# Sixteen images through a convolution, expert and window kernel: a new order of outputs and prologue, and b2 as a two-row pass that opens each PSUM segment

## The diff under test

New order of outputs and prologue, and the bias pass.

- Each segment's PSUM bank is opened by one float32r pass: stationary `pick` (128x112, ones in rows 0 and 32), moving `b2s` (b2's high part in row 0, its low part in row 32), broadcast over the tiles. The transposed gates, the bias product, its copies and its adds are gone.
- The outputs of a group are scaled and stored one image a step instead of three in one step.
- In the prologue the last 4 of the first image's 9 taps are matmuls with diagonal matrices, the signs of the binary weights are made by ScalarE alone and after the first convolution, the low part of `w1` is made by VectorE instead of GpSimd, and PE runs products of zeros at the start and before the first hidden layer.
- ScalarE's first part of the last layer norm moves behind its first two chunks.

```diff
+        def out_images(n, j, g, steady):
+            if not steady and n >= IMAGES:
+                return [(out_group(n, j, g, steady), i) for i in range(GROUP)]
+            if not steady and n < 1 + 2 * GROUP:
+                return []
+            return [(g - 3, 2) if j == 0 else (g - 2, j - 1)]
...
-            for copy in range(3):
-                for t in range(TILES):
-                    row = copy * STACK + t * EXPERTS
-                    sp.dma_start(b2_raw[row:row + EXPERTS, t, :], b2).then_inc(bias_loaded, 16)
+            for row in (0, LOW_ROW):
+                sp.dma_start(b2_raw[row:row + 1, :, :], b2.rearrange("(o e) d -> o e d", o=1)).then_inc(bias_loaded, 16)
...
+            def keep_warm(count):
+                for i in range(count):
+                    mm(yp[1][0:CH, 0:448], warm[:, 0:CH], warm[:, :], start=True, stop=True)
...
+            def first_conv_products(h):
+                r0, r1 = HALF[h][0] * TILE_ROWS, HALF[h][1] * TILE_ROWS
+                for tap in range(FIRST_TAPS, TAPS):
+                    row, col = tap // 3, tap % 3
+                    last = mm(hp[h][0:CH, 0:hwidth(h)].rearrange("c (r w) -> c r w", w=SIDE), diag[:, tap - FIRST_TAPS, :],
+                              xpad[:, row + r0:row + r1, col:col + SIDE], start=(tap == FIRST_TAPS), stop=(tap == TAPS - 1))
+                last.then_inc(conv_rest_ready, 1)
...
-                        for i in range(HALF[h][1] - HALF[h][0]):
+                        tiles = HALF[h][1] - HALF[h][0]
+                        if c == 0:
+                            mm(yp[seg % 2][0:TP, 0:tiles * CH].rearrange("p (t c) -> p t c", c=CH), pick[:, :],
+                               b2s[:, e, :].unsqueeze(1).to_broadcast([128, tiles, CH]), start=True, stop=False,
+                               skip_group_check=True)
+                        for i in range(tiles):
                             last = mm(yp[seg % 2][0:TP, i * CH:(i + 1) * CH], hbuf[k % 4][:, i * TP:(i + 1) * TP],
-                                      w2s[:, e, c, :], start=(c == 0 and i == 0), stop=(c == HCH - 1),
-                                      skip_group_check=True)
+                                      w2s[:, e, c, :], start=False, stop=(c == HCH - 1), skip_group_check=True)
...
-                def expert_bias(h, q):
-                    mm(aux[q][0:TP, 0:(t1 - t0) * CH], gatesT[:, :],
-                       b2d[:, t0:t1, :].rearrange("k t c -> k (t c)"), start=True, stop=True).then_inc(bias_ready, 1)
...
                 chunks(0, 1)
-                if doing_m:
-                    pe.wait_ge(gstack_steps, 2 * n + 2)
-                    nc.tensor.transpose(aux[1][0:CH, 0:TP], gstack[:, :], ident[0:TP, 0:TP]).then_inc(gatesT_ready, 1)
...
-                if doing_m:
-                    pe.wait_ge(gatesT_copied, n + 1)
-                    if has_scale(n, j, steady):
-                        spread_maxima(0, 128, g, aux[1][:, 384:512])
-                    expert_bias(0, 1)
...
+            pe.wait_ge(warm_set, 1)
+            keep_warm(9)
+            pe.wait_ge(const_loaded, 16 * CONST_LOADS)
+            pe.wait_ge(rowsums_ready, 1)
+            group_sums()
             run_steps(pe, step)
...
-                if doing_m:
-                    for h in range(2):
-                        t0, t1 = HALF[h]
-                        dve.wait_ge(bias_ready, 2 * n + h + 1)
-                        if h == 0 and has_scale(n, j, steady):
-                            spread_read(0, 128, aux[1][:, 384:512])
-                        v.tensor_tensor(tok[j][:, t0:t1, :], tok[j][:, t0:t1, :],
-                                        aux[1 + h][0:TP, 0:(t1 - t0) * CH].rearrange("p (t c) -> p t c", c=CH),
-                                        ALU.add).then_inc(bias_added, 1)
...
-                if doing_a:
+                if not steady and n == -1:
+                    conv_taps(0, 0, FIRST_TAPS)
+                    dve.wait_ge(conv_steps, FIRST_TAPS)
+                    for h in range(2):
+                        dve.wait_ge(conv_rest_ready, h + 1)
+                        v.tensor_tensor(conv[:, hcols(h)], conv[:, hcols(h)], hp[h][0:CH, 0:hwidth(h)],
+                                        ALU.add).then_inc(conv_steps, FIRST_REST)
...
-                if has_out(n, j, steady) and doing_a:
-                    group_out_shared(out_group(n, j, g, steady))
+                if doing_m:
+                    for group, i in out_images(n, j, g, steady):
+                        out_shared(group, i)
...
-            pool.wait_ge(set_pool, 4)
-            gp.tensor_tensor(w1l[:, :, :], w1_raw[:, :, :], w1h[:, :, :].bitcast(F32), ALU.subtract).then_inc(set_pool, 1)
```

More of the change, by code:

```diff
@@ L115, in wait @@
         self.eng.wait_ge(self.sem, self.base + self.n)
-CONST_LOADS, FW_LOADS, WEIGHT_LOADS = 2, 3, 6
+CONST_LOADS, FW_LOADS, W1_LOADS, WEIGHT_LOADS = 2, 3, 4, 2
+FIRST_TAPS = 5
+FIRST_REST = 2
 GATE_COLS = TILES * EXPERTS
-STACK = 32
+LOW_ROW = 32
 LN_VAR = 4
@@ L156, in metaformer @@
         taps = sb("taps", [CH, TAPS])
+        diag = sb("diag", [CH, TAPS - FIRST_TAPS, CH])
+        warm = sb("warm", [TP, 448])
         gw_raw = sb("gw_raw", [KROW, EXPERTS])
@@ L254, in metaformer @@
         fw_loaded = sem("binary_weights_loaded")
+        w1_loaded = sem("w1_loaded")
         loaded = sem("weights_loaded")
         rows_set = sem("rows_set")
-        set_act, set_dve, set_pe, set_pool = (sem(f"setup_{e}") for e in ("act", "dve", "pe", "pool"))
+        warm_set = sem("warm_set")
+        u_rows_set = sem("u_rows_set")
+        tap_signs = sem("tap_signs")
+        diag_set = sem("diag_set")
+        signs_ready = sem("signs_ready")
+        signsT_ready = sem("signsT_ready")
+        signs_copied = sem("signs_copied")
+        w1h_set = sem("w1h_set")
+        w1l_set = sem("w1l_set")
+        gws_set = sem("gws_set")
+        means_ready = sem("means_ready")
+        conv_rest_ready = sem("conv_rest_ready")
+        b2_zeroed = sem("b2_zeroed")
+        rowsums_ready = sem("rowsums_ready")
+        groupsums_ready = sem("groupsums_ready")
+        groupsums_copied = sem("groupsums_copied")
+        group_means_ready = sem("group_means_ready")
+        bias_high_ready = sem("binary_bias_high_ready")
+        bias_low_ready = sem("binary_bias_low_ready")
         x_loaded = [sem(f"x_loaded{i}") for i in range(GROUP)]
@@ L367, in out_group @@
             return g - 1 if not steady and n == LAST + 2 else g - 2
+        def out_images(n, j, g, steady):
[4 more added lines that the diff above has]
+            return [(g - 3, 2) if j == 0 else (g - 2, j - 1)]
         def run_steps(eng, step):
-            for n in range(-1, 2 * GROUP - 1):
+            for n in range(-1, 3 * GROUP - 1):
                 step(n, n % GROUP, n // GROUP, False)
-            with eng.Fori(1, GROUPS - 1) as g:
+            with eng.Fori(2, GROUPS - 1) as g:
                 for j in range(GROUP - 1, 2 * GROUP - 1):
@@ L389, in step @@
                     sp.dma_start(tok[(j + 2) % GROUP][:, :, :], x_v[n + 2]).then_inc(x_loaded[(j + 2) % GROUP], 16)
[L390 to L394, removed]
+                for group, i in out_images(n, j, g, steady):
+                    sp.wait_ge(out_done[i], group + 1)
+                    sp.dma_start(out_v[group * GROUP + i], y2[i][:, :, :]).then_inc(y2_free[i], 16)
                 if not steady and n == IMAGES:
@@ L430, in _ @@
             mm = nc.tensor.matmul
[L433 to L444, removed]
+            def keep_warm(count):
+                for i in range(count):
+                    mm(yp[1][0:CH, 0:448], warm[:, 0:CH], warm[:, :], start=True, stop=True)
+            def group_sums():
+                for k in range(HCH):
+                    member = kst[:, C_SG1 + k * (GROUPS + 1):C_SG1 + (k + 1) * (GROUPS + 1)]
+                    mm(hp[2][0:GROUPS + 1, 0:1], member, rowsum1[:, k:k + 1], start=(k == 0), stop=(k == HCH - 1))
+                mm(hp[2][0:CH, 1:2], kst[0:CH, C_SG2:C_SG2 + CH], rowsum2[:, :], start=True, stop=True).then_inc(groupsums_ready, 1)
@@ L446, in binary_signs, with group_means @@
+            def group_means():
+                for o in range(HCH):
+                    last = mm(hp[2][:, 4 + o:5 + o], kst[0:GROUPS + 1, C_GS1 + o * 128:C_GS1 + (o + 1) * 128], groupsum1[:, :],
+                              start=True, stop=True)
+                last.then_inc(group_means_ready, 1)
             def binary_signs():
-                pe.wait_ge(set_pool, 2)
+                pe.wait_ge(signs_ready, 1)
                 for k in range(HCH):
-                    nc.tensor.transpose(aux[1][0:CH, k * 128:(k + 1) * 128], fw1_raw[:, k, :], ident)
+                    nc.tensor.transpose(hp[2][0:CH, k * 128:(k + 1) * 128], fw1_raw[:, k, :], ident)
@@ L549, in binary_out @@
                     last.then_inc(y2p_ready, 1)
+                if not steady and n == 1:
+                    pe.wait_ge(bias_low_ready, 1)
```

(134 more changed lines are left out.)

134 lines of the change are left out of this document (56 added, 78 removed).

## The program it belongs to

```python
x = x + _L0_conv_ref(_ln_c(x), L0_conv_w)          # 3x3, signs of the weights
t = t + _L0_ffn_ref(_ln_t(t), gate_w, gate_b, w1, b1, w2, b2)
x = x + _L1_conv_ref(_ln_c(x))                     # windows: 5 columns, 20 channels
t = t + _L1_ffn_ref(_ln_t(t), W1, b1, W2, b2)

# _L0_ffn_ref
h = jax.nn.gelu(jnp.einsum('bsd,edh->ebsh', x, w1) + b1[:, None, None, :], approximate=False)
y = jnp.einsum('ebsh,ehd->ebsd', h, w2) + b2[:, None, None, :]
out = jnp.einsum('bse,ebsd->bsd', masked, y)       # masked: the gates of the two best experts

# _L1_ffn_ref: groups of 3 images; the 16th image is outside every group
Wb = jnp.sign(wg - wg.mean())                      # for each of 5 groups of rows
gamma = jnp.max(jnp.abs(ag))                       # over a group of images
xq = jnp.clip(ag * QB / (gamma + EPS), -QB + EPS, QB - EPS)
```

## Baseline

| quantity | value |
|---|---|
| median time of 3 runs | 854.26 us |
| the profiled execution, its own time | 856.54 us |
| its span | 854.8 us |
| PE busy | 766.6 us (90%) |
| PE weight loads (PEld) busy | 733.2 us (86%) |
| VectorE (DVE) busy | 696.8 us (82%) |
| ScalarE (ACT) busy | 550.9 us (64%) |
| GpSimd (POOL) busy | 185.1 us (22%) |
| the chain of waits by engine | PE 65%, DVE 17%, ACT 8%, issue 5% |
| matmuls `yp<-w2s,h` | 2688, 325.7 us busy |

### One profiled run, no edit

One profiled execution on the slowest core, in us unless ns is written; L12 is line 12 of the kernel. 1 busy time (PEld: TensorE's weight loads), 2 busy tenths in 40 slices (PEclk: granted clock), 3 DMA queues, 4 the chain that ended last, 5 costly groups with the idle time before them and its releaser, 6 DMA issues.

```text
span 854.8 us, 17974 instructions
## 1 busy us (share of the span) xinstructions
PE 766.6 (90%) x6299; PEld 733.2 (86%) x6299; DVE 696.8 (82%) x1775; ACT 550.9 (64%) x1435; POOL 185.1 (22%) x171
## 2 busy tenths in 40 slices
PE   2299999999899999999899999989999998999873
PEld 1199989999898989898798989879898997999773
DVE  4766888988989888888888888888888889856665
ACT  4065667676859586777658677665867767585640
POOL 7212131313131121303112030321203022210200
PEclk9999999999999999999899999989999999999786
DMA  6000000000000000000100000010000001000012
GB/s 141 0 1 2 1 15 2 15 2 15 1 16 1 16 1 2 15 2 17 44 16 1 2 15 1 18 44 14 4 2 16 1 16 43 2 1 1 1 43 58
DMA packets 29601, 13.00 MB, mean 15 GB/s; under 512 B 28893, under 2 KB 29374, under 8 KB 29503
## 3 DMA queue, kind: packets, MB, share of 16 engines
q1 hardware_dynamic: 29502, 11.74, 5.8%
HBM read 6.92 MB, written 4.82 MB: 14 GB/s over the span
## 4 chain that ended last, share of the span: by engine, by line
PE 65%; DVE 17%; ACT 8%; issue 5%; DMA 2%; POOL 1%; SPq 0%; DVEq 0%; ACTq 0%; POOLq 0%
PE yp L494 22%; PE hp L472 6%; PE aux L547 6%; PE hp L473 6%; PE hp L474 6%; PE aux L509 5%; PE aux L515 4%; DVE den L1132 3%; DVE conv L1013 3%; PE aux L463 2%; PE aux L541 2%; ACT u L837 2%; ACT xn L837 2%; PE aux L542 2%; DVE ln_st L976 2%
## 5 line engine op out<-in xcount | busy, mean ns | idle before, releaser
L494 PE MATMUL yp<-w2s,h 128*112 128x96 f32 x2688 | 325.7, 262 | 4.0 <-issue 2.8
L770 ACT ACTIVATE h<-hp 128x448 f32<-128x448 f32 (+1 forms) x384 | 191.9, 500 | 195.9 <-PE hp L474 192.3
L494 PEld LDWEIGHTS yp<-w2s,h 128*112 128x112 f32 x2688 | 307.4, 179 | 9.9 <-issue 3.5
L1353 POOL TENSOR_TENSOR ln_rstd<-ln_var,minus_half 112x7 f32<-112x7 f32 x63 | 113.3, 1799 | 422.9 <-DVE ln_var L990 422.8
L472 PE MATMUL hp<-uh,w1h 97*128 97x448 f32 (+1 forms) x384 | 165.1, 430 | 0.0
L1013 DVE SCALAR_TENSOR_TENSOR conv<-xpad,taps,conv 96x784 f32<-96x784 f32 x128 | 136.6, 1067 | 3.5
L473 PE MATMUL hp<-ul,w1h 97*128 97x448 f32 (+1 forms) x384 | 132.6, 345 | 0.0
L474 PE MATMUL hp<-uh,w1l 97*128 97x448 f32 (+1 forms) x384 | 132.2, 344 | 0.0
L781 ACT ACTIVATE part<-yp,gates 112x96 f32<-112x96 f32 x448 | 117.0, 346 | 0.6 <-PE yp L494 0.6
L1098 DVE TENSOR_TENSOR tok<-tok,part 112x384 f32<-112x384 f32 (+1 forms) x128 | 67.5, 527 | 50.0 <-ACT part L781 49.2
L474 PEld LDWEIGHTS hp<-uh,w1l 97*128 97x128 f32 x384 | 73.2, 191 | 3.3
(11 more groups left out here) (151 smaller groups left out, 1194.1 us busy)
## 6 DMA issues: line engine op xcount, KB each, us to landing
tok<-in_x_dram SPq DMA_DIRECT2D x16, 294.0 KB, 3.0
out_dram<-y SPq DMA_DIRECT2D x15, 294.0 KB, 3.3
w_raw<-in_L_ffn_w_dram SPq DMA_DIRECT2D x1, 576.0 KB
w2s<-in_L_ffn_w_dram SPq DMA_DIRECT2D x1, 576.0 KB
kst<-in_const_dram SPq DMA_DIRECT2D x1, 531.0 KB, 4.2
b_raw<-in_L_ffn_b_dram SPq DMA_DIRECT2D x21, 1.5 KB
out_dram<-x SPq DMA_DIRECT2D x1, 294.0 KB, 2.8
fw_raw<-in_L_ffn_W_dram SPq DMA_DIRECT2D x2, 144.0 KB
```

The costliest lines, as they stand in the source:

```text
L494: last = mm(yp[seg % 2][0:TP, i * CH:(i + 1) * CH], hbuf[k % 4][:, i * TP:(i + 1) * TP], w2s[:, e, c, :], start=(c == 0 and i == 0), stop= ...
L770: nc.scalar.activation(hbuf[k % 4][:, 0:wd], hp[k % 3][:, 0:wd], ACT.Gelu).then_inc(gelu_done, 1)
L1353: gp.tensor_tensor(rstd[k][:, :], var[k][:, :], minus_half[:, :], ALU.pow).then_inc(rstd_ready[k], 1)
```

## Forecast, written ahead of the run

TensorE was taken to bound ordinary steps and VectorE those storing a group; 854.3 us less 18 (outputs), 5 (bias) and 9 (prologue) gave 822 us, with 824 us predicted as likeliest, range 814 to 838.

## Measured

Change in run time: -4.1%.

The changed kernel took 818.02 us (median of 4 runs, 816.51 to 818.78) against 853.3 us before (4 runs, 851.15 to 855.17). The ratio is 0.9585, with a 95% interval of 0.9556 to 0.9615. The profiled execution of the changed kernel spans 814.5 us against 854.8 us; the 40.3 us between these two spans are more than the 35.3 us between the medians, because the profiled run after is the shortest of its kernel and the one before is longer than the timed ones. In the experiments a median is over all runs, while a ratio leaves out the two slow ones, 1733.82 us of the kernel before and 4299.9 us of the one with the bias part alone.

A forecast was written before the change was run, and what follows sets the result against it.

The forecast's parts named there:

- Outputs, forecast 18 us: Steps that store a group: putting out one image a step spreads the extra VectorE work and gives 18 us back.
- the three dear steps: Steps before the tail that store a group, set by VectorE: about 7.7, 7.5 and 3.9 us over an ordinary step.
- Bias, forecast 5 us: Ordinary steps: TensorE's wait for the transposed gates goes, eight passes come; 5 us less over 16 steps.
- the eight passes: New 384-wide bias passes on TensorE in each step: about 0.18 us each, about 1.3 us for the eight.
- the 0.9 us that the forecast's own terms give: Ordinary step: net cost of the passes if TensorE's wait for the gates is replaced by another wait, 0.9 us.
- The forecast's -0.3 us a step for 16 steps: Bias in ordinary steps: the part counted of a net -0.5 us a step, 5 us in all.
- Prologue, forecast 9 us: Before the steps: fewer, undisturbed VectorE taps give about 8 us, earlier start 2 us, w1's split costs 1 us.
- the forecast's 2 us: Prologue: the gain claimed from the earlier start, 2 us.
- The strongest way to a slower kernel: Every step: output work delays the layer norm, TensorE waits, outputs give nothing back; 859 us, chance of slower 0.03.

The follow-up runs named there:

- the one with the bias part alone: Kernel before with only the two-row passes in place of the gated product and ScalarE's layer norm moved behind its first two chunks: 846.26 us, ratio 0.9863.

## Afterwards

### Why the prediction was right

The kernel went from 853.3 to 818.02 us because idle time went from TensorE at three places of about equal size: 12.4 to 13.8 us in the prologue, 7 us (by ratios) to 13.5 us (step by step in the traces) at the outputs, and 12 to 13 us by the order of ScalarE's work at the start of a step. In the traces the three make about 40 of 40.3 us; the medians, 35.3 us apart, lie between the sums of the lower and the upper ends. The new form of the bias, the part that seems the largest in the diff, is worth nothing by itself in the kernel before.

What bounds the kernel. The prediction held that TensorE sets the ordinary steps and VectorE those that store a group. That was right: after the change an ordinary step is 47.02 us with TensorE busy for 46.91 us, and the steps that carry one output each are 47.0 to 48.0 us (49.0 us at the loop's branch) where one of 55.26 us stood.

Outputs, forecast 18 us. The direction and the mechanism were right, the size too large. With the three outputs of a group put together again the changed kernel took 828.47 us and not 818.02 us: 10 us by the medians, 7 us by the ratios to the kernel before, and 5.0, 3.6 and 4.8 us, 13.5 us in all, at the three groups of the traces. The last is an upper end, as it sets the slowest execution of one kernel against the fastest of the other. The forecast took nearly all that the three dear steps cost before over ordinary ones, 7.7, 7.5 and 3.9 us, as what comes back. Two things stay. The steps that carry one output each are not free: from the first of them to the step of 48.00 us they are seven and take 4.2 us more than seven ordinary ones. And part of those 4.2 us is the back branch of the loop. Before, the first two dear steps each held one, where TensorE stood idle for 1.22 and 1.58 us with nothing to wait for; one remains, with 1.25 us, since the loop was unrolled further. The two steps around it take 96.1 us, those around the first group, outside the loop now, 95.0 us. Before, the dear steps with a branch also had a granted clock of 0.94 and the third, 3.7 us shorter than the first, had neither, so branch and clock together account for that difference there. What each is worth is read from single steps, not from a run that changes it alone.

Bias, forecast 5 us. The gain was mis-sized, and the reason given for it was wrong in one point. The forecast took the 1.43 us wait of TensorE for the transposed gates as something that belongs to the gated product and goes with it, and priced the eight passes at 1.3 us. With the new form of the bias and the new order of ScalarE put into the kernel before, and nothing else, it took 846.26 us in place of 855.98 us, a gain of 11.7 us by the ratio. With nothing but ScalarE's layer norm moved behind its first two chunks, and the gated product kept, it took 843.59 us, a gain of 12.8 us by the ratio. So the wait came from the order on ScalarE: a layer norm of 1.54 us stood ahead of the copy of the gates. In that kernel an ordinary step is 46.42 us and TensorE never idle; with the passes it is 47.03 us, so they cost a net 0.6 us a step there, near the 0.9 us that the forecast's own terms give. In the traces they get part of it back in the first steps, where the two spared additions of VectorE count (40.04 against 41.52 us for one step). The forecast's -0.3 us a step for 16 steps was too little: over all, TensorE waited 14.3 us for the copied gates before and never after. No run keeps the gated product in the changed kernel, so which form is better there is open.

Prologue, forecast 9 us, measured 13.8 us in the two profiled executions at the mark of step 0, TensorE's first transposes there (49.88 us before, 36.12 us after), and 12.4 us at the least when other traces with the same prologues are compared. The forecast had the taps and the start of the chain. It had no term for the two copies of binary weights, 0.9 us, that stood on VectorE between the last tap and the transposes of the convolution, nor for the speed of TensorE's products in the prologue. With w1's low part on VectorE alone, the kernel before took 851.1 us and its eight taps 10.33 us in place of 13.38 us: a tap that took 4.08 us, from 19.65 us on, had been held by GpSimd's instruction from 18.69 to 22.89 us. The Trainium skill, "SBUF — State Buffer", section "SBUF: two separate sides", says that a port pair shared by the two engines is an exclusive lock, also between a VectorE instruction with two inputs in SBUF and a GpSimd one that reads SBUF: whichever starts first has it for the whole instruction and the other blocks. With that rule this trace agrees: the tap ended 0.84 us after GpSimd's instruction did. Two more taps of the eight were long, 1.66 and 2.26 us, each beside another GpSimd instruction; in the changed kernel all four that are left there take 1.03 us. With all nine taps on VectorE the changed kernel took 823.23 us and its mark was 4.3 us later. Four taps of 1.07 us less two additions of about 0.5 us would have given 3.2 us. The trace has three things more: with products on TensorE the transposes of the first half start before VectorE has finished the second half, one of the nine taps took 1.65 us beside a GpSimd instruction, and the transposes behind the longer row of taps ran at a granted clock of 0.50. Without the products of zeros the changed kernel took 821.59 us, too near for the time to tell; in its trace the 16 convolution products take 7.57 us in place of 5.48 us, and the mark is 2.2 us later. The rest is the start: the first tap begins at 13.09 us and not at 16.05 us, 3.0 us against the forecast's 2 us, but with ScalarE's order alone changed, and the prologue of before, it begins at 15.13 us, so about 1 us of this is variation between executions.

The sum, 824 us for a measured 818 us, came near in part by luck: the outputs were taken too high while the bias part and the prologue were taken too low. The strongest way to a slower kernel, that the output work would delay the next layer norm in every step, did not come: VectorE has 41.7 to 43.5 us of work in those steps of 47 to 49 us.

### What to carry to other kernels

A wait that a profile puts down to one operand is first a question about the order of the engine that makes it: here moving four small ScalarE instructions, 1.54 us, behind two chunks gave as much as that and a new form of the whole product that waited. When a change of form and a change of order come in one diff, run the order alone. And where costly steps fall on the same place as a loop's branch or a fall of the clock, take the cost of the work from a run that undoes it alone: the third of the dear steps before, which had neither, cost 3.9 us over an ordinary step, and putting the outputs together in the changed kernel cost 4.8 us there.

### What the runs showed of the hardware that was not expected

At the loop's back branch the engines stop, each where it reaches it. In every trace TensorE has as many such stops in the steady steps, with all its inputs there ("issue" as what ended them), as the loop has back branches: two before, one of 1.25 us in the changed kernel, where VectorE stands still for 2.62 us. The two of before, then those of the changed kernel:

```profile
401.94 1.02 PE L494 MATMUL yp<-w2s,h 128*112 128x96 f32 x8 [1.22 <-issue]
...
552.74 1.02 PE L494 MATMUL yp<-w2s,h 128*112 128x96 f32 x8 [1.58 <-issue]
```

```profile
524.64 0.43 PE L525 MATMUL yp<-b2s,pick 128*112 128x384 f32 x1 [1.25 <-issue]
...
528.79 0.46 DVE L1155 TENSOR_TENSOR tok<-tok,part 112x288 f32<-112x288 f32 x1 [2.62 <-issue]
```

Who started first decided in the contention of VectorE and GpSimd here: before, the tap that began at 18.59 us, 0.1 us ahead of GpSimd's 4.20 us instruction, took 1.04 us, and the next took 4.08 us.
